# Two norms' variances in three steps each, and new instruction orders on four engines, in an eight-core vision block

## What was changed

`variance` becomes three calls, `variance_gap`, `variance_square` and `variance`, with the same instructions in the same order and other calls between them in VectorE's list. The lists of GpSimd, ScalarE, VectorE and TensorE are in a new order, many calls go to another engine, and the banks are given out anew; SyncE's list of transfers is unchanged. The core of the diff follows: the engine strings, GpSimd's list, the variances, and parts of the lists of VectorE and TensorE; the rest of the lists, ScalarE's among them, and `BANKS` are left out.

```diff
 ENGINES = {
-    "x2_normal": "vvaaaavvaaaaaaaa", "first_high": "-vvaav", "first_low": "-vvvvv", "wp_high": "vaavva", "wp_low": "gvvvvv",
-    "pat_high": "vaaaaaaaa", "pat_low": "vvvggvggg", "embed_T": "vaavvava", "ht_done": "vavaaava", "q_done": "vaaaaaaa",
-    "p_normal": "aaavaavaavvaaaav", "pt_done": "aavvaavvaaaaaaaa", "z_high": "avavaaaa", "prev_r": "aaaavvaa",
-    "prev_k": "aaaavvaa", "relu_done": "avaavvva", "kk_done": "aaaaaava", "result_done": "gggvvggv", "ov_high": "v",
-    "ov_low": "v", "added": "vv", "x_row_copied": "a", "x_line_copied": "aaa", "w_high": "v-vva", "w_low": "g-vgv",
-    "h_high": "avavaava", "h_low": "vggvgvvg", "r_high": "vavaaaaa", "r_low": "ggvvvgvv", "k_high": "vaaaaaaa",
-    "k_low": "gggggvvv", "kk_high": "vaaavvav", "kk_low": "vvggvvvv",
+    "x2_normal": "vvvvaaaaaaaavvaa", "first_high": "-vavaa", "first_low": "-vvvvv", "wp_high": "vvvavv", "wp_low": "vvgvvv",
+    "pat_high": "vaaavaaaa", "pat_low": "vvvggggvg", "embed_T": "aaavvvav", "ht_done": "vvaaaavv", "q_done": "aaaaavaa",
+    "p_normal": "avvaavvvaavvavav", "pt_done": "vvaavvaaaaaaaaaa", "z_high": "vvvaavaa", "prev_r": "aaaaaava",
+    "prev_k": "aaaaaava", "relu_done": "avavaava", "kk_done": "aaavaaaa", "result_done": "ggvvvvvv", "ov_high": "v",
+    "ov_low": "g", "added": "gg", "x_row_copied": "v", "x_line_copied": "vvv", "w_high": "a-aav", "w_low": "g-vgg",
+    "h_high": "vvavvvav", "h_low": "vvgvvvvg", "r_high": "avaaaaav", "r_low": "vggvggvv", "k_high": "aaaavaav",
+    "k_low": "vvvvgvvv", "kk_high": "vavavava", "kk_low": "gvvgvgvv",
 }
...
             pool.wait_ge(power_made, 1)
-            wp_low_part(pool, 0); hidden_low(pool, 0, 1); patches_low(pool, 2, 0); patches_low(pool, 2, 1); rstd_of_x(0)
-            patches_low(pool, 3, 0); rstd_of_x(1); weight_low_part(pool, 0); patches_low(pool, 3, 1); weight_low_part(pool, 3)
-            patches_low(pool, 3, 2); hidden_low(pool, 1, 0); rstd_of_x(2); hidden_low(pool, 2, 0); rstd_of_x(3)
-            hidden_low(pool, 3, 1); rstd_of_y(0); rstd_of_y(1); r_low_part(pool, 0, 0); k_low_part(pool, 0, 0)
-            k_low_part(pool, 0, 1); r_low_part(pool, 0, 1); rstd_of_y(2); k_low_part(pool, 1, 0); k_low_part(pool, 1, 1)
-            rstd_of_y(3); result(pool, 0, 0); kk_low_part(pool, 1, 0); kk_low_part(pool, 1, 1); k_low_part(pool, 2, 0)
-            result(pool, 0, 1); r_low_part(pool, 2, 1); result(pool, 1, 0); result(pool, 2, 1); result(pool, 3, 0)
+            wp_low_part(pool, 2); chunk_sum(pool, 0); chunk_sum(pool, 1); patches_low(pool, 2, 0); patches_low(pool, 2, 1)
+            patches_low(pool, 2, 2); patches_low(pool, 3, 0); rstd_of_x(0); ov_low_part(pool); weight_low_part(pool, 0)
+            patches_low(pool, 3, 2); weight_low_part(pool, 3); weight_low_part(pool, 4); hidden_low(pool, 1, 0); rstd_of_x(1)
+            rstd_of_x(2); hidden_low(pool, 3, 1); rstd_of_x(3); rstd_of_y(0); rstd_of_y(1); kk_low_part(pool, 0, 0)
+            r_low_part(pool, 0, 1); rstd_of_y(2); r_low_part(pool, 1, 0); result(pool, 0, 0); rstd_of_y(3)
+            kk_low_part(pool, 1, 1); k_low_part(pool, 2, 0); r_low_part(pool, 2, 0); r_low_part(pool, 2, 1)
+            result(pool, 0, 1); kk_low_part(pool, 2, 1)
...
-            def variance(a, v, stats, parts, made):
+            def variance_gap(a, v, stats, parts):
 
                 mean_e, m2_e, mean_o, m2_o = (stat[v][a][:, :, j] for j in (1, 2, 4, 5))
-                mean_gap, m2_eps, neg_mean2 = mean_gaps[v][a], m2_epss[v][a], neg_means2[v][a]
                 dve.wait_ge(*stats.done(a, BLOCKS - 1))
-                dve.tensor_tensor(mean_gap[:], mean_e, mean_o, ALU.subtract).then_inc(parts.sem(a), 1)
-                dve.scalar_tensor_tensor(m2_eps[:], m2_e, D * EPS, m2_o, ALU.add, ALU.add).then_inc(parts.sem(a), 1)
+                dve.tensor_tensor(mean_gaps[v][a][:], mean_e, mean_o, ALU.subtract).then_inc(parts.sem(a), 1)
+                dve.scalar_tensor_tensor(m2_epss[v][a][:], m2_e, D * EPS, m2_o, ALU.add, ALU.add).then_inc(parts.sem(a), 1)
                 if v == "Y":
-                    dve.scalar_tensor_tensor(neg_mean2[:], mean_e, -1.0, mean_o, ALU.mult, ALU.subtract).then_inc(parts.sem(a), 1)
+                    dve.scalar_tensor_tensor(neg_means2[v][a][:], mean_e, -1.0, mean_o, ALU.mult, ALU.subtract
+                                             ).then_inc(parts.sem(a), 1)
+
+            def variance_square(a, v, parts):
+                mean_gap = mean_gaps[v][a]
                 dve.wait_ge(*parts.done(a, 0))
                 dve.scalar_tensor_tensor(mean_gap[:], mean_gap[:], 0.25, mean_gap[:], ALU.mult, ALU.mult).then_inc(parts.sem(a), 1)
                 if v == "Y":
                     dve.wait_ge(*parts.done(a, 2))
-                    dve.tensor_scalar_mul(neg_mean[a][:], neg_mean2[:], 0.5).then_inc(parts.sem(a), 1)
+                    dve.tensor_scalar_mul(neg_mean[a][:], neg_means2[v][a][:], 0.5).then_inc(parts.sem(a), 1)
+
+            def variance(a, v, parts, made):
                 dve.wait_ge(*parts.done(a, 4 if v == "Y" else 2))
-                dve.scalar_tensor_tensor(var_eps[v][a][:], m2_eps[:], 1.0 / D, mean_gap[:], ALU.mult, ALU.add
+                dve.scalar_tensor_tensor(var_eps[v][a][:], m2_epss[v][a][:], 1.0 / D, mean_gaps[v][a][:], ALU.mult, ALU.add
                                          ).then_inc(made.sem(a), 1)
 
+            def variance_gap_x(a):
+                variance_gap(a, "X", stats_x, parts_x)
+
+            def variance_gap_y(a):
+                variance_gap(a, "Y", stats_y, parts_y)
+
+            def variance_square_x(a):
+                variance_square(a, "X", parts_x)
+
+            def variance_square_y(a):
+                variance_square(a, "Y", parts_y)
+
             def variance_x(a):
-                variance(a, "X", stats_x, parts_x, var_x)
+                variance(a, "X", parts_x, var_x)
 
             def variance_y(a):
-                variance(a, "Y", stats_y, parts_y, var_y)
+                variance(a, "Y", parts_y, var_y)
...
-            patches_low(dve, 1, 1); hidden_high(dve, 0, 1); chunk_sum(dve, 0); patches_low(dve, 1, 2); hidden_low(dve, 0, 0)
-            chunk_sum(dve, 1); statistics_x(0, 0); statistics_x(0, 1); statistics_x(0, 2); statistics_x(0, 3)
-            ht_part(dve, 0, 0); variance_x(0); embedding(dve, 1, 1); centre(0); patches_low(dve, 2, 2); centre(1)
-            statistics_x(1, 0); statistics_x(1, 1); statistics_x(1, 2); statistics_x(1, 3); ht_part(dve, 1, 0); variance_x(1)
-            embedding(dve, 2, 0); weight_high_part(dve, 0); weight_high_part(dve, 2); weight_high_part(dve, 3)
...
-            statistics_y(0, 0); negate(3, 1); statistics_y(0, 1); statistics_y(0, 2); inverse(3, 0); second_h(1, 0)
-            inverse(3, 1); statistics_y(0, 3); normal(dve, 3, 3); second_h(1, 1); variance_y(0); statistics_y(1, 0)
-            statistics_y(1, 1); shift_of_y(0); x2_tokens(dve, 0, 0); x2_tokens(dve, 0, 1); statistics_y(1, 2)
-            statistics_y(1, 3); variance_y(1); z_low_part(2, 0); z_low_part(2, 1); shift_of_y(1); x2_tokens(dve, 1, 2)
-            mix_r(0, 0); x2_tokens(dve, 1, 3); r_high_part(dve, 0, 0); mix_k(0, 0); mix_k(0, 1); second_h(2, 0)
-            k_high_part(dve, 0, 0); second_h(2, 1); z_low_part(3, 0); z_low_part(3, 1); statistics_y(2, 0); statistics_y(2, 1)
-            statistics_y(2, 2); mix_k(1, 0); statistics_y(2, 3); mix_r(0, 1); mix_r(1, 0); variance_y(2); second_h(3, 0)
-            mix_k(1, 1); second_h(3, 1); mix_r(1, 1); relu(dve, 0, 1); shift_of_y(2); statistics_y(3, 0); statistics_y(3, 1)
-            statistics_y(3, 2); statistics_y(3, 3); kk_high_part(dve, 0, 0); variance_y(3); kk_low_part(dve, 0, 0)
-            kk_low_part(dve, 0, 1); r_high_part(dve, 1, 0); shift_of_y(3); previous_r(dve, 2, 0); previous_r(dve, 2, 1)
-            r_low_part(dve, 1, 0); r_low_part(dve, 1, 1); gating(0, 0); previous_k(dve, 2, 0); previous_k(dve, 2, 1)
...
+            hidden_high(dve, 0, 0); hidden_high(dve, 0, 1); hidden_low(dve, 0, 0); hidden_low(dve, 0, 1)
+            patches_low(dve, 1, 1); patches_low(dve, 1, 2); statistics_x(0, 0); statistics_x(0, 1); statistics_x(0, 2)
+            statistics_x(0, 3); ht_part(dve, 0, 0); variance_gap_x(0); embedding(dve, 1, 1); patches_high(dve, 2, 1)
+            variance_square_x(0); centre(0); centre(1); variance_x(0); ov_high_part(dve); weight_low_part(dve, 2)
+            patches_low(dve, 3, 1); embedding(dve, 2, 0); ht_part(dve, 0, 1); embedding(dve, 2, 1); halve(dve)
...
+            x2_tokens(dve, 0, 3); second_h(1, 1); z_high_part(dve, 2, 1); z_low_part(2, 0); statistics_y(1, 0)
+            statistics_y(1, 1); statistics_y(1, 2); statistics_y(1, 3); z_low_part(2, 1); variance_gap_y(1); mix_k(0, 0)
+            mix_k(0, 1); variance_square_y(1); mix_r(0, 0); variance_y(1); k_low_part(dve, 0, 0); k_low_part(dve, 0, 1)
+            second_h(2, 0); r_low_part(dve, 0, 0); z_low_part(3, 0); z_low_part(3, 1); second_h(2, 1); shift_of_y(1)
```

(116 more changed lines are left out.)

24 lines of the change are left out of this document (3 added, 21 removed), and 26 rows, old and new, of the table BANKS.

## The computation

```python
# x: 64 images, 14 x 14 patches of 16 x 16 x 3 pixels -> h: (64, 196, 256)
h = patches @ W + b + pos
n = (h - mean(h)) / sqrt(var(h) + 1e-5)
s = where(causal, n @ qk @ n.T / 16, -inf)
h = h + softmax(s) @ n @ ov
y = (h - mean(h)) / sqrt(var(h) + 1e-5)
xr = mu_r * y + (1 - mu_r) * shifted(y)       # shifted: the token before, zero for the first
xk = mu_k * y + (1 - mu_k) * shifted(y)
out = h + sigmoid(xr @ W_r) * (square(relu(xk @ W_k)) @ W_v)
```

## Where the time went without the edit

| | before |
|---|---|
| time, median of 3 runs | 125.08 us (124.86 to 125.58) |
| the profiled execution | 124.7 us, span 122.6 us |
| spans of the 8 cores | 121.6 to 122.6 us |
| TensorE busy | 108.4 us (88%), 671 matmuls |
| VectorE busy | 96.6 us (79%) x269 |
| ScalarE busy | 66.7 us (54%) x163 |
| GpSimd busy | 45.7 us (37%) x50 |
| granted TensorE clock | 0.978 to 0.995 |

### Its profile

The page is one execution under the profiler, slowest core; times in us unless marked ns, Lnnn a source line. Parts: engine busy times, 40 slices in busy tenths (PEclk is TensorE's granted clock), DMA queues, the critical chain, the costliest instruction groups (busy, mean ns, idle before and its releaser), DMA issues. The chain is left out here.

```text
span 122.6 us, 2138 instructions; the slowest of 8 cores (121.6 to 122.6 us)
## 1 busy us (share of the span) xinstructions
PE 108.4 (88%) x671; PEld 101.2 (83%) x671; DVE 96.6 (79%) x269; ACT 66.7 (54%) x163; POOL 45.7 (37%) x50
## 2 busy tenths in 40 slices
...
GB/s 62 229 279 286 320 310 335 321 129 0 0 1 50 0 0 5 1 53 1 50 0 5 0 3 0 5 0 0 0 0 0 3 0 71 65 65 3 57 130 140
...
## 3 DMA queue, kind: packets, MB, share of 16 engines
...
## 5 line engine op out<-in xcount | busy, mean ns | idle before, releaser
L550 POOL TENSOR_TENSOR rstd_shift<-var_epsY,minus_half 98x4 f32<-98x4 f32 x4 | 5.0, 1258 | 23.2 <-DVE var_epsY L673 23.2
L496 POOL TENSOR_TENSOR gate<-gate,h2T 128x392 f32<-128x392 f32 x5 | 6.0, 1208 | 12.4 <-DVE gate L735 12.4
L279 POOL TENSOR_TENSOR hL<-hT,hH 128x392 fp32r<-128x392 f32 x4 | 4.2, 1058 | 16.9 <-DVE hH L273 11.9
L888 PE MATMUL bank<-hT,q 128*98 128x98 f32 (+1 forms) x64 | 9.7, 297 | 0.0
L909 PE MATMUL bank<-PT,ht 98*128 98x196 f32 (+1 forms) x64 | 9.5, 301 | 0.0
L909 PEld LDWEIGHTS bank<-PT,ht 98*128 98x128 f32 x64 | 9.3, 191 | 0.0
L888 PEld LDWEIGHTS bank<-hT,q 128*98 128x98 f32 x64 | 8.3, 166 | 0.2
L273 ACT ACTIVATE ht<-bank 98x512 f32<-98x512 f32 x5 | 2.9, 589 | 9.7 <-DVE statX L652 9.7
L545 POOL TENSOR_TENSOR rstd<-var_epsX,minus_half 98x4 f32<-98x4 f32 x4 | 4.9, 1224 | 8.5 <-DVE var_epsX L673 8.4
L780 PE MATMUL bank<-pat2H,WpH 128*128 128x392 f32 x16 | 6.0, 375 | 2.2 <-DVE pat2L L279 2.2
L584 ACT ACTIVATE P<-P,neg_max 98x98 f32<-98x98 f32 (+1 forms) x16 | 6.5, 412 | 2.2 <-DVE neg_max L702 2.1
...
## 6 DMA issues: line engine op xcount, KB each, us to landing
...
```

Of the source, the lines that this page charges most:

```text
L496: eng.tensor_tensor(o, o, h2T[a][:, c, :], ALU.add).then_inc(result_done.sem(a, c), 1)
L550: pool.tensor_tensor(inverse, var_eps["Y"][a][:], minus_half[:], ALU.pow).then_inc(rstd_y.sem(a), 1)
L888: pe.matmul(bank("S", a, i)[0:TT, query_block(h)], q[a % Q_RING][:, c, qs], hT[a][:, c, ks], start=c == 0, stop=False)
```

## Timing with the edit

The edit cost 2.1% of the run time.

The changed kernel takes 127.78 us (median of 4 runs, 126.91 to 128.61) against 125.03 us before. The ratio is 1.0212, with a 95% interval of 1.0131 to 1.0292: slower, clear of the noise, though the interval leaves open whether by more or by less than 2%. The profiled execution took 127.41 us and its slowest core, core 6, has a span of 125.5 us.

What follows compares the result with a forecast made beforehand. TensorE, busy 108.4 of 122.6 us, could change only in its waits; VectorE was the limit from 80 to 110 us. 125.1 - 1.6 (embedding) + 0.5 (feed-forward) = 124.0 us, range 122.3 to 126.2 us.

Steps and rivals of the forecast that it cites:

- The embedding: 1.6 of 3.0 us back: In the embedding, TensorE's waits of 2.2 us (third chunk group's low part) and 0.8 us (GpSimd's root) shrink by 1.6 us.
- 0.7 us comes back because GpSimd disturbs VectorE less: From 80 to 110 us, a guess that less disturbance by GpSimd returns 0.7 us of VectorE's added 2.2 us.
- The feed-forward stage: 0.5 us lost to VectorE's added load: From 80 to 110 us VectorE gains about 2.2 us of work, 0.6 us net, of which 0.5 us reaches TensorE.
- The variances: Splitting them returns 0.9 us (four times 0.22) to VectorE at Y's halved mean; X's lie earlier, where VectorE has idle time.
- the same 671 products: TensorE's instructions stay the same 671, busy 108.4 of 122.6 us, so the change can only shorten or lengthen its waits.
- The way named for the other side: Feed-forward: VectorE falls behind, all 2.2 us reach TensorE, embedding gains only 1 us: 126.3 us; slower by over 0.5%: 0.26.

## Looking back

### Why the prediction was wrong

**Outcome.** Forecast were 124.0 us (122.3 to 126.2) and a gain; measured were 127.78 against 125.03 us, a ratio of 1.0212 (1.0131 to 1.0292).

**The main cause.** On seven of eight cores VectorE's subtraction for the low part of the last pair's second chunk group took 7.31 us instead of about 0.97 us, because GpSimd worked through six SBUF instructions without a gap; it ended 0.82 us after the last of them. TensorE stood 4.2 us for it and then ran at the half clock, 1.2 GHz: products of 0.34 us took 0.53 us. This is shown: with GpSimd made to wait until that subtraction was done, it took 0.96 us and the kernel 123.85 us; with the next long VectorE instruction, the halving of a weight, moved to ScalarE as well, 122.02 us. The one core that escaped in the profiled execution had a span of 119.1 us, against 121.6 to 122.6 us before.

**The embedding: 1.6 of 3.0 us back.** Its waits, 2.2 us for the third chunk group's low part on VectorE and 0.8 us for GpSimd's root, did go, both of them. The step that failed is what stood behind it: it counted the one low part that goes to GpSimd, priced the new lists by the instructions' undisturbed durations and asked only whether GpSimd, with three low parts in a row, would be late. It had no term for the low part that comes the other way, from GpSimd to VectorE (the string `pat_low` turns from `ggg` to `gvg` for the last pair), and that was the subtraction held off. GpSimd was not late. Its unbroken run was the harm, on the engine beside it. The profile before held the warning: the 2.2 us wait itself came from a subtraction of the same size that took 2.6 us beside GpSimd, where others took 0.97 us, and GpSimd's weight subtraction took 2.84 us beside VectorE's casts instead of 1.3 us. From the timeline of the kernel before, on core 0 (start us, us; POOL is GpSimd, DVE is VectorE):

```profile
27.76 1.95 POOL L279 TENSOR_TENSOR pat0L<-pix,pat0H 128x784 fp32r<-128x784 f32 x1 [1.41 <-ACT pat0H L273]
...
27.93 2.61 DVE L279 TENSOR_TENSOR pat2L<-first,pat2H 128x784 fp32r<-128x784 f32 x1
```

**"0.7 us comes back because GpSimd disturbs VectorE less."** In the feed-forward stage, for which it was made, this guess had the right sign: the low parts of r and k took VectorE 720 and 730 ns on average before and 555 and 556 ns after, 1.3 us over eight of them, while the second norm's last multiplication rose from 289 to 582 ns, 1.2 us in all. Over the kernel it had the wrong sign. GpSimd's total did fall (45.7 to 42.3 us), but in these runs the disturbance went by how its instructions were strung together, not by their total: VectorE's busy time rose from 96.6 to 104.5 us, and over 6 us of that is the one subtraction in the embedding.

**The feed-forward stage: 0.5 us lost to VectorE's added load.** The load came as counted, and VectorE was busy 9.94, 10.00 and 9.62 of 10 us from 80 to 110 us. TensorE lost nothing by it: from 80 us to its last product it waited 2.0 us, against 2.7 us before, and 2.0 us again in the kernel of 122.02 us. Even these 2.0 us go with hold-offs and not with the load. A VectorE multiplication on 98 x 4 values, the second norm's shift, meets a GpSimd subtraction that starts at nearly the same moment. In the kernel in which GpSimd waits, on core 0 and then on core 6:

```profile
91.16 1.03 POOL L279 TENSOR_TENSOR xrL<-xr,xrH 128x392 fp32r<-128x392 f32 x1 [0.29 <-ACT xrH L273]
91.19 1.01 DVE L700 TENSOR_TENSOR rstd_shift<-neg_mean,rstd_shift 98x4 f32<-98x4 f32 x1
...
94.11 1.07 POOL L279 TENSOR_TENSOR xrL<-xr,xrH 128x392 fp32r<-128x392 f32 x1 [0.29 <-ACT xrH L273]
94.12 0.17 DVE L700 TENSOR_TENSOR rstd_shift<-neg_mean,rstd_shift 98x4 f32<-98x4 f32 x1
```

Where it took 1.0 us, the next pair's shift took 1.0 us too, and TensorE then waited 2.0 us in this stage: so on nine of the sixteen cores profiled with that kernel and with the one whose wait was filled. On the seven others both took 0.15 to 0.17 us and TensorE waited for nothing there. No experiment took these two apart.

**The variances.** The forecast gave splitting them 0.9 us in the second half, as the halved mean took 370 ns where a step of its size takes 154 ns, and put that down to its wait for the step before. That reading was wrong. 370 ns is the mean of three that took 0.17 us and one of 0.97 us, and that one met GpSimd. In the kernel before, on core 0:

```profile
87.98 1.09 POOL L279 TENSOR_TENSOR xrL<-xr,xrH 128x392 fp32r<-128x392 f32 x1 [2.37 <-ACT xrH L273]
...
88.12 0.97 DVE L671 TENSOR_SCALAR neg_mean<-minus_mean_twiceY 98x4 f32<-98x4 f32 x1
```

It did fall to 159 ns, 0.8 us in all, but the hold-off only moved on, to the shift. In the new orders, once GpSimd waits, one piece or three steps gave 124.23 and 123.85 us, within the intervals. Put into the kernel before with the next pair's statistics between the steps, the split cost 2.1 us (127.10 us), about 1.5 us of it since those calls wait for TensorE and the second norm comes later.

**The clock was in no term.** The prediction said that with the same 671 products the change could only move TensorE's waits. Filling the 4.2 us with products of a zero tile kept the clock at 1.00 and gave 125.35 us, with the subtraction still at 7.33 us: 2.4 us less than the 127.78 us, by the clock after the wait alone. It shows in the busy time of the slowest core too: 111.5 instead of 108.4 us for the same 671 instructions, while the sum of the waits hardly changed (10.5 and 10.2 us). The kernel before was not free of it (0.83 from 30 to 40 us on five cores), so not all of the 2.4 us is new. The Trainium skill's TensorE: Matmul & The Clock Gate, section What's actually happening, says that the throttled state is the default and activity releases it. The trace agrees: idle 4.2 us, 1.2 GHz after it, and no drop once the gap was filled. After the 2.2 us of idleness in the kernel before, it fell on five cores and not on three.

**The way named for the other side.** It was VectorE falling behind in the feed-forward stage, at 126.3 us. The kernel did end on that side, by another way.

The Trainium skill's SBUF — State Buffer, section SBUF: two separate sides, says that VectorE and GpSimd share one pair of ports under an exclusive lock, which the first holds for a whole instruction while the other is blocked. The trace agrees on who is hit (instructions from SBUF to SBUF; those that read PSUM took 0.61 to 0.68 us beside a busy GpSimd), but the measured hold-off was longer than one instruction: it went across the ends of four of GpSimd's, up to the end of the run.
